# Attention values kept on chip through three attentions, three memsets behind a normalisation, and register loads in an earlier stage

### What is the reference?

```
x = x + attention(layernorm(x), ctx, ctx, mask)              # 16 heads of 16, masked scores set to 1e-9
z = layernorm(x)
x = x + layernorm(s + ffn_top1(s)),  s = layernorm(z + self_attention(z))   # 4 experts, one per token
x = x + attention(layernorm(x), ctx, ctx, bias)              # per-head side bias, added twice, and a common one
x = x + moe(layernorm(x))                                    # 16 experts, 2 per token, and 2 shared ones
```

### What does the change do?

It has three parts.

1. `V` is allocated once, with 17 columns per head and key tile, and stays in SBUF until the third attention has ended. All projections write into it and `weigh` reads it there, indexed by head. Gone are the DRAM copies, their 12 stores and 48 loads, the buffers `v`, and the waits on `s_vs` and `s_v` and those of SP on `s_o`. In the second attention the values are 17 columns wide instead of 32.
2. POOL writes the ones in the first projection alone. In the second its three memsets of the rings wait for `s_qT`, that is for all eight transposed copies.
3. The 19 register loads move from the start of PE's program in the tile stage to the end of its program in the first routing, behind a wait for `s_ix`.

```diff
+        self.V = self.sb("V", [P, NBH, ST, DK + 1], ctx=ctx)
...
@@ in project
-            V = self.sb("V", [P, NBH, ST, VW], ctx=ctx)
+            V = self.V
...
                         if n % ST == ST - 1:
                             b = n // ST
-                            eng.wait_ge(s_v, n + 1)
-                            if b == 0:
-                                eng.wait_ge(s_pad, 1)
-                            eng.dma_start(VS[:, b * H:(b + 1) * H], V[:, b * H:(b + 1) * H]).then_inc(s_vs, 16)
...
                     for slot, s in enumerate(s_st):
                         eng.wait_ge(s, stored[slot][len(jobs)])
-                    eng.wait_ge(s_vs, 16 * B)
...
                 @block.gpsimd
                 def _(eng):
-                    eng.memset(V[:, :, :, DK:VW], 1.0).then_inc(s_pad, 1)
+                    if first:
+                        eng.memset(V[:, :, :, DK:DK + 1], 1.0)
                     if ring is not None:
                         rq, rk = ring
-                        eng.wait_ge(s_pad, 1)
+                        eng.wait_ge(s_qT, KD * B)
+                        eng.sem_inc(s_pad, 1)
                         eng.memset(rq[AUX:SHIFT].bitcast(F32), 0.0).then_inc(s_pad, 1)
...
-    def load_values(self, eng, VS, v, g, sem):
-
-        eng.dma_start(v[:, g % 2], VS[:, g * GROUP:(g + 1) * GROUP]).then_inc(sem, 16)
...
-    def weigh(eng, pO, v, VW, PT, g, kt, cols):
+    def weigh(eng, pO, V, PT, g, kt, cols):

         for j in range(GROUP):
-            ins = eng.matmul(pO[j * STRIP:j * STRIP + VW, cols], v[:, g % 2, j, kt, :], PT[:, g % 2, j, kt, cols],
+            ins = eng.matmul(pO[j * STRIP:j * STRIP + DK + 1, cols], V[:, g * GROUP + j, kt, :], PT[:, g % 2, j, kt, cols],
                              start=(kt == 0 and cols.start == 0), stop=(kt == ST - 1 and cols.stop == S))
...
@@ in attention_turned
-                        if i % GROUP == 2 and i // GROUP > 0:
-                            g = i // GROUP
-                            need(eng, s_o, g - 1)
-                            self.load_values(eng, VS, v, g, s_v[g % 2])
...
@@ in attention_direct
-                        if pair % 2 == 0 and 2 <= pair // 2 - 1:
-                            g = pair // 2 - 1
-                            eng.wait_ge(s_o, g - 1)
-                            self.load_values(eng, VS, v, g, s_v[g % 2])
...
@@ in route_top1, PE
                     eng.matmul(ps[:, 1, 0:E0 * NT], ones[:], rhs, start=True, stop=True).then_inc(s_p, 1)
+                    eng.wait_ge(s_ix, 1)
+                    self.expert_of_tile = [eng.value_load(tile_expert[0:1, i:i + 1], min_val=0, max_val=E0 - 1) for i in range(L0_TILES)]
...
@@ in top1_tiles, PE
-                    expert = [eng.value_load(tile_expert[0:1, i:i + 1], min_val=0, max_val=E0 - 1) for i in range(L0_TILES)]
+                    expert = self.expert_of_tile
```

More of the change, by code:

```diff
@@ L167, in place, with place_ring @@
         self.zeros = self.sb("zeros", [P, S])
+        self.V = self.sb("V", [P, NBH, ST, DK + 1], ctx=ctx)
+    def place_ring(self, ctx):
         self.q = self.sb("q", [P, 2, 2, S], F32R, ctx=ctx)
@@ L278, in norm_and_transpose, with project @@
         return tensor, scalar, s_ev
-    def project(self, src, nat, qT, kvT, context, wq, wk, wv, bq, bk, bv, q_scale, QS, KS, VS, VW, mask=None, common=None, first=False, ring=None):
+    def project(self, src, nat, qT, kvT, context, wq, wk, wv, bq, bk, bv, q_scale, QS, KS, mask=None, common=None, first=False, ring=None):
         nc = self.nc
@@ L295, in project @@
             pv = self.ps("pv", [P, 4, 512], ctx)
-            names = ("s_w", "s_p", "s_t", "s_hi", "s_lo", "s_pv", "s_v", "s_one", "s_pad", "s_vs")
-            s_w, s_p, s_t, s_hi, s_lo, s_pv, s_v, s_one, s_pad, s_vs = (self.sem(n, ctx) for n in names)
+            names = ("s_w", "s_p", "s_t", "s_hi", "s_lo", "s_pv", "s_v", "s_one", "s_pad")
+            s_w, s_p, s_t, s_hi, s_lo, s_pv, s_v, s_one, s_pad = (self.sem(n, ctx) for n in names)
             s_st = [self.sem("s_st", ctx) for _ in range(4)]
@@ L516, in finish_group, with attention_turned @@
                           o[:, :, :, 0:DK], rec[:].to_broadcast([P, ST, GROUP, DK]), ALU.mult).then_inc(s_n, 1)
-    def attention_turned(self, QS, KS, VS, VW, O, mask=None, common=None, side=None):
+    def attention_turned(self, QS, KS, O, mask=None, common=None, side=None):
         nc = self.nc
@@ L543, in attention_turned @@
             s_s, s_x, s_nm, s_pad, s_p, s_t, s_ea, s_ed, s_o, s_oc, s_b, s_r, s_n, s_m = (self.sem(n, ctx) for n in names)
-            s_qk, s_v, s_c = ([self.sem(n, ctx) for _ in range(2)] for n in ("s_qk", "s_v", "s_c"))
+            s_qk, s_c = ([self.sem(n, ctx) for _ in range(2)] for n in ("s_qk", "s_c"))
             s_f = [self.sem("s_f", ctx) for _ in range(slots)]
@@ L655, in _ @@
                                 eng.wait_ge(s_ed, GROUP * (g + 1))
-                            ins = self.weigh(eng, pO, v, VW, PT, g, kt, slice(0, S))
+                            ins = self.weigh(eng, pO, self.V, PT, g, kt, slice(0, S))
                             if kt == ST - 1:
@@ L721, in _, with attention_direct @@
                                 eng.copy(OT[:].rearrange("c (a q) -> c a q", q=ST), pO[:].rearrange("c (q a) -> c a q", q=ST)).then_inc(s_oc, 1)
-    def attention_direct(self, QS, KS, VS, VW, O, ring):
+    def attention_direct(self, QS, KS, O, ring):
         nc = self.nc
@@ L741, in attention_direct @@
             s_s, s_x, s_pad, s_nt, s_nc, s_t, s_e, s_o, s_oc, s_b, s_r, s_n = (self.sem(n, ctx) for n in names)
-            s_v, s_out = ([self.sem(n, ctx) for _ in range(2)] for n in ("s_v", "s_out"))
+            s_out = [self.sem("s_out", ctx) for _ in range(2)]
             s_qk, s_sh = ([self.sem(n, ctx) for _ in range(RING)] for n in ("s_qk", "s_sh"))
@@ L851, in _ @@
                             if kt == 0:
-                                eng.wait_ge(s_v[g % 2], 16 * (g // 2 + 1))
                                 eng.wait_ge(s_e, 2 * GROUP * (g + 1))
                                 need(eng, s_oc, g)
-                            ins = self.weigh(eng, pO, v, VW, PT, g, kt, slice(0, S))
+                            ins = self.weigh(eng, pO, self.V, PT, g, kt, slice(0, S))
                             if kt == ST - 1:
@@ L1853, in build @@
         KS = p.dram("k_stacks", [NBH, DK, 2, S])
-        VN, VM = DK + 1, STRIP
-        VS = p.dram("v_rows", [P, NBH, ST, VN])
-        VS2 = p.dram("v_rows2", [P, NBH, ST, VM])
         with ExitStack() as ctx:
             O = p.sb("O", [P, NT, D], ctx=ctx)
+            p.place_ring(ctx)
             with ExitStack() as inner:
@@ L1864, in build @@
                 p.project(p.x, O, zT, cT, t["ctx_1024"], t["L0_xattn_Wq"], t["L0_xattn_Wk"], t["L0_xattn_Wv"], None, None, None,
-                          DK ** -0.5, QS, KS, VS, VN, mask, first=True)
-            p.attention_turned(QS, KS, VS, VN, O, mask=mask)
+                          DK ** -0.5, QS, KS, mask, first=True)
+            p.attention_turned(QS, KS, O, mask=mask)
             p.output(O, t["L0_xattn_Wo"], None, p.x, p.x)
@@ L1881, in build @@
                     sT = p.sb("sT", [P, KD, N], ctx=deep)
-                    p.project(p.x, src, sT, sT, None, f["Wq"], f["Wk"], f["Wv"], f["bq"], f["bk"], f["bv"], -DK ** -0.5, QS, KS, VS2, VM, ring=ring)
-                p.attention_direct(QS, KS, VS2, VM, O, ring)
+                    p.project(p.x, src, sT, sT, None, f["Wq"], f["Wk"], f["Wv"], f["bq"], f["bk"], f["bv"], -DK ** -0.5, QS, KS, ring=ring)
+                p.attention_direct(QS, KS, O, ring)
                 p.output(O, f["Wo"], f["bo"], src, src)
@@ L1898, in build @@
                 cT = p.sb("cT", [P, KD, N], ctx=inner)
-                p.project(p.x, O, zT, cT, t["ctx_1024"], f["Wq"], f["Wk"], f["Wv"], f["bq"], f["bk"], f["bv"], -DK ** -0.5 / 2, QS, KS, VS, VN, common=common)
+                p.project(p.x, O, zT, cT, t["ctx_1024"], f["Wq"], f["Wk"], f["Wv"], f["bq"], f["bk"], f["bv"], -DK ** -0.5 / 2, QS, KS, common=common)
             side = t["fside_Bx16xSxS2_0"].rearrange("b h (p t) k -> (b h) p t k", p=P)
-            p.attention_turned(QS, KS, VS, VN, O, common=common, side=side)
+            p.attention_turned(QS, KS, O, common=common, side=side)
             p.output(O, f["Wo"], f["bo"], p.x, p.x)
```

9 lines of the change are left out of this document (removed).

### What did one profiled run look like?

How to read it: one execution, slowest core, us unless ns; L and a number is a source line. 1 busy time by engine, 2 the same in 40 slices (tenths; PEclk the granted TensorE clock), 3 DMA queues, 4 the chain that set the end, 5 groups by cost and what they waited for, 6 DMA issues and landing times. The chain is left out here.

```text
span 1962.1 us, 24310 instructions
## 1 busy us (share of the span) xinstructions
PE 1598.8 (81%) x8256; PEld 1036.8 (53%) x8256; DVE 1126.5 (57%) x2686; ACT 789.2 (40%) x1239; POOL 470.0 (24%) x247
## 2 busy tenths in 40 slices
PE   6799999788999983099718389889868999799993
PEld 3466666554444433099704255555554556566672
DVE  6699999475677737022287488888653440122224
ACT  2388888321555650022103477777512121111110
POOL 0000000110000001311100599999422134021111
PEclk9799999887799996599959699999978999899997
DMA  7633333045233214446336798898351001644424
GB/s 270 239 106 101 106 106 85 25 166 156 71 82 94 86 47 145 151 155 202 123 123 254 267 329 302 285 305 289 118 203 55 1 22 65 201 143 138 156 78 142
DMA packets 145441, 293.88 MB, mean 150 GB/s; under 512 B 24752, under 2 KB 70960, under 8 KB 135216
## 3 DMA queue, kind: packets, MB, share of 16 engines
q1 hardware_dynamic: 137952, 276.28, 42.6%
q0 software_dynamic: 5264, 14.06, 2.1%
q10 hardware_dynamic: 2112, 2.10, 0.3%
HBM read 224.01 MB, written 68.34 MB: 149 GB/s over the span
## 5 line engine op out<-in xcount | busy, mean ns | idle before, releaser
L677 DVE CUSTOM_DVE_ANT_0 X<-pS,M 128x512 f32<-128x512 f32 x512 | 340.1, 689 | 78.1 <-POOL M L602 53.0
L616 PE MATMUL pS<-k,q 65*128 65x512 f32 (+1 forms) x512 | 254.6, 500 | 88.1 <-DVE mx L677 52.1
L602 POOL TENSOR_TENSOR M<-C,M 128x2048 f32<-128x2048 f32 x64 | 290.6, 4585 | 93.4 <-DMA M<-in_fside_Bx16xSxS 93.3
L625 PE MATMUL pT<-ident,X 128*128 128x128 f32 x2048 | 307.3, 273 | 0.3 <-ACT PT L713 0.3
L625 PEld LDWEIGHTS pT<-ident,X 128*128 128x128 f32 x2048 | 255.3, 141 | 39.9 <-issue 3.5
L869 DVE TENSOR_REDUCE nm<-pS 128x1 fp32r<-128x512 f32 x256 | 167.5, 687 | 78.6 <-PE pS L810 66.2
L616 PEld LDWEIGHTS pS<-k,q 65*128 65x128 f32 (+1 forms) x512 | 98.4, 193 | 212.8 <-DVE mx L677 125.3
L503 PE MATMUL pO<-PT,v 128*17 128x512 f32 (+1 forms) x1536 | 203.9, 607 | 1.0 <-ACT OT L896 1.0
L705 ACT ACTIVATE X<-X,nm 128x512 f32<-128x512 f32 x256 | 164.0, 712 | 34.5 <-DVE nm L683 34.5
L705 ACT ACTIVATE X<-X,mx 128x512 f32<-128x512 f32 x256 | 164.8, 716 | 21.8 <-DVE mx L677 21.6
L690 DVE COPY PT<-pT 128x1024 f32<-128x1024 f32 x128 | 156.1, 1220 | 6.4 <-PE pT L625 6.4
(11 more groups left out here) (263 smaller groups left out, 2175.0 us busy)
## 6 DMA issues: line engine op xcount, KB each, us to landing
M<-in_fside_Bx16xSxS SPq DMA_DIRECT2D x64, 1024.0 KB, 7.2
w<-in_L_ffn_ew SPq DMA_DIRECT2D x48, 512.0 KB, 4.8
w<-in_L_ffn_W SPq DMA_DIRECT2D x23, 1024.0 KB, 13.2
q<-q_stacks SPq DMA_DIRECT2D x192, 64.0 KB, 3.2
k<-k_stacks SPq DMA_DIRECT2D x128, 64.0 KB, 3.0
M<-mask SPq DMA_DIRECT2D x16, 512.0 KB, 3.7
xs<-top_in SPq DMA_DIRECT2D x51, 128.5 KB, 4.9
k_stacks<-hi SPq DMA_DIRECT2D x24, 256.0 KB, 2.2
```

What stands on the lines that cost most here:

```text
L602: eng.tensor_tensor(M[:, slot], C[:, b % 2], M[:, slot], ALU.subtract).then_inc(s_m, 1)
L616: eng.matmul(pS[:, qt % 2, :], of, by, start=True, stop=True).then_inc(s_s, 1)
L625: ins = eng.transpose(pT[:, kt, qt * P:(qt + 1) * P], X[:, t % 3, qt, kt * P:(kt + 1) * P], self.ident[:])
L677: eng.tensor_tensor_reduce(X[:, i % 3, qt, :], pS[:, qt % 2, :], M[:, slot, qt, :], 2.0 if mask is None else 1.0, HIGHEST if mask is None ...
```

### How long did it take before?

| | |
|---|---|
| runs | 1972.05, 1954.13, 1953.15 us; median 1954.13 |
| profiled execution | 1963.83 us, span 1962.1, mean granted clock 0.908 |
| PE busy | 1598.8 us (81%), 8256 matmuls |
| VectorE busy | 1126.5 us (57%) |
| ScalarE busy | 789.2 us (40%) |
| POOL busy | 470.0 us (24%) |
| DMA | 293.88 MB, 150 GB/s over the span |

### What happened to the run time?

The edit saved 0.92% of the run time.

Ten runs each: 1941.5 us median (1933.8 to 1948.9) against 1957.5 (1952.3 to 1972.1), ratio of the means 0.9908, 95% interval 0.9881 to 0.9934. By this ratio it is 18 us less (13 to 23), where 23.6 were forecast; the medians lie 16 apart. The profiled execution took 1940.5 us (span 1938.7, granted clock 0.908).

What follows compares the result with a forecast made beforehand. PE was taken to bound the first two attentions, POOL or its bias loads the third, and waits the changed heads and ends. Terms summing to 23.6 us, off 1954.1, gave 1930.5 us; range 1920 to 1949.

Steps and rivals of the forecast that it cites:

- head of the second projection: POOL's memsets hold VectorE's L219 and first four L227; moved behind the transposed copies, all jobs start 8.86 us earlier.
- its jobs beside the memsets: Second projection: the moved memsets do not delay VectorE's work in the first jobs; 0, at most 5.5 us lost.
- its end: Second projection: without the value store, SP's wait after the k store goes and the block ends 2.8 us earlier.
- end of the first projection: SP's last wait is for the mask store, which remains without the value store ahead; 0.5 us, between 0 and 2.6.
- end of the third projection: The bias store is last and loses the value store's company; 0.3 us gained, between 0 and 2.6.
- head of the tile stage: The 19 register loads move into routing's idle time, so PE's first transpose starts 9.6 us earlier (8.3 to 10.4).
- third attention: Without 16 value loads POOL waits less for bias tiles; 1.5 us gained, bounds 0 and 7.6.
- second attention: Values narrow from 32 to 17 columns, but a product streams the same 512 columns and loads are issued ahead; 0.
- Rival 2: Second projection: the memsets hold VectorE's jobs and PE loses up to 5.5 us, giving 1936; chance 0.11.
- rival 3: Tile stage: it starts no earlier because first weights or tile are late; the 9.6 us is gone, 1940; chance 0.09.
- shift whole: Second attention's start: 24 matmuls (12.57 us) on operands already there simply move earlier, no load replacing the removed wait.
- Rival 1: Second attention: narrower values keep the clock low, 3.8 us per head pair; chance 0.12 for twelve pairs or more, 0.09 for fewer.

Runs made afterwards that it cites:

- filler: One 128x128 matmul added behind each of the second attention's first ten heads: changed kernel 0.9846 (1926.4 us), kernel before 0.9945 (1946.1 us), both against the kernel before.
- width alone: Kernel before, with the second attention's weighted sums using only the 17 useful columns of the 32 loaded: 1.0015 of the kernel before, 1959.8 us.
- width undone: Changed kernel, with the second attention's weighted sums on 32-column operands again, values still on chip: 0.9922 of the kernel before, 1942.1 us.
- memset move alone: Kernel before, with only the second projection's three ring memsets moved behind the transposed copies: 0.9979 of the kernel before, 1953.9 us.
- the best version: Changed kernel plus one 128x128 matmul behind each of the second attention's first ten heads, and 4 instead of 12 opening matmuls: 0.9791, 1916.6 us.

### Why was the prediction right, and which step was off?

The time lay in the range, the sign was right, and the forecast of 23.6 us just misses the interval of 13 to 23. But the time lay in the range because that reached over the rivals' times up to 1949: the forecast's own part ended at 1934, and the outcome that had 0.59, faster by over 1%, did not come. Of the 11 us between 1930.5 and 1941.5, 3.4 are the level of the kernel before (median 1954.1 of the three runs then known, 1957.5 of ten); the rest is the saving. Term by term:

| term | forecast | measured |
|---|---|---|
| head of the second projection | 8.86 | 9.1 in the trace |
| its jobs beside the memsets | 0 | 0 (751, 692 and 425 ns) |
| its end | 2.8 | 2.87 |
| end of the first projection | 0.5 | 0.8 (the first attention's first clear at 74.92 instead of 75.74) |
| end of the third projection | 0.3 | 0.2 (from the bias store's issue to the next stage's first load 4.37 us instead of 4.54) |
| head of the tile stage | 9.6 | 9.9 in the trace; 9 (6 to 12) alone |
| third attention | 1.5 | nothing shown |
| **second attention** | **0** | **8.2 given back** in the trace |
| sum | 23.6 | 14.7; 14.5 between the two profiles up to the end of the third attention; 18 (13 to 23) in the runs |

The local steps at the heads and ends were right to some tenths, the large ones because each was read from a stretch in which the trace showed the same work with and without the obstacle. The 1.5 of the third attention had no such stretch. Rival 2 (VectorE held) and rival 3 (the tile stage starts no earlier) did not occur.

**The step that failed** is the one on the second attention, "a product streams the same 512 columns, so 0", and with it the sentence that the stage's opening matmuls "shift whole". The stage has no fixed length: it was 272 to 275 us in three profiles whose second projection was left as it was, 278 to 284 in five that shorten it, and 264 to 275 in the six with filler. Rival 1 had the place and the sign, and the size that came (two pairs at 3.8 us each) lies in its "0.09 for one to eleven", but for the long stretch it had the wrong cause. It named the width of the values; the runs with width alone and with width undone show that the long stretch does not follow it, and the memset move alone brings the longer stretch with values of the old width. Where weighing begins, in the kernel before and after:

```profile
504.45 1.94 PE L503 MATMUL pO<-PT,v 128*32 128x512 f32 x8
```

```profile
493.30 1.91 PE L500 MATMUL pO<-PT,V 128*17 128x512 f32 x8
```

What is shown: the stretch begins in the heads ahead of the first weighted sums, and 128-row matmuls among these heads remove it. It does not end where weighing begins: it goes on for 7 us before, 15 after, 27 with the memset move alone and 34 with width undone. It is longer than in the kernel before in four of the five profiles with a shorter second projection and no filler. Not settled is what fixes its length, nor what brings the short stretches, which hold about half of what the changed kernel gave back. Each length is also from one execution, and executions of one kernel differ: of the sixteen of the kernel before that were run beside its version with filler, the shortest (1955.2 us) had a granted clock of 0.908 and the longest (1968.9) 0.902.

### What carries over to other kernels?

A saving at a barrier need not simply shift what comes behind: a stage that runs in part at half clock can come out longer, so look for low rows of granted clock behind each place that you shorten. Where PE is busy and its clock still low, ask which matmuls it runs: ten extra full-size ones, 10 us of work, made the kernel before 11 us faster (7 to 14) and the changed one 12 (4 to 20). And when the sum of the parts is not in the total, make the disputed stage steady in both kernels and measure the difference again.

### What did the runs show that was not expected?

- Granted clock 0.50 for 37 to 65 us with PE busy 95% of the time (35.59 of 37.45 us in the kernel before), most of its work matmuls of 65 and 97 rows; with a 128-row matmul behind each of the first ten heads the same stretch is at full clock.
- Short stretches of half clock, 3 to 7 us each, later in the second attention: 15 in the eight profiles with 17 columns there, 3 in the six with 32. Width alone gave 1.0015 (0.9998 to 1.0033). Whether narrow values cost these few microseconds is suggested, not shown; the best version was not tried with 32 columns.
- A two-input VectorE operation beside a memset that only writes: 692 ns, not held, while L227 beside such a memset in the kernel before took up to 4.5 us.
